# out_b by one matmul of two bias rows that opens each batch's output projection, instead of GpSimd's addition to the kept rows

## The chip, the cores and the metric

The kernel runs on one core of one Trainium2 chip. The metric is the device time of one execution in microseconds (us); before the change it is 657.81 us, the median of three runs (656.26 to 657.88).

## What the reference computes

A block over x of 16 batches, 512 rows and 128 columns. Two branches start from the same normalised rows: a recurrent mixer, which yields s, and a mixture of eight experts with two chosen for each row, which yields g. The result is x + s * silu(g). `out_b`, the subject of this change, is the bias of the mixer's last product.

```
xn = layernorm(x)
# mixer: a second norm, in_w, sigmoid gate, causal conv of 7 taps, linear recurrence, mix_w
u = norm(xn) @ in_w + in_b ;  g, v = split(u)
v = conv(v) + scan(v) @ mix_w + mix_b
s = xn + (sigmoid(g) * v) @ out_w + out_b
# experts: top 2 of 8 by xn @ Wr, softmax weights
f = sum over the two experts of  w * (silu(xn @ Wg) * (xn @ Wu)) @ Wd / sqrt(12)
out = x + s * silu(f)
```

All is float32; products that need more than one pass of the float32r form are made of three matmuls (high by high, high by low, low by high).

## The kernel before, in words

Each engine's program is written out by hand; semaphores join the engines, and nothing is scheduled by a planner.

**Start.** Rows are loaded, normalised, kept in `xn` (a record of 133 columns for each row, of which the first 128 are the row), and routed. GpSimd (POOL) builds constants and prepares the mixer's weights (L581 to L588), then scatters the rows of the first stage into `sorted_x` in HBM, in the order of their experts (L604, an indirect DMA for 128 rows and one choice). VectorE (DVE) computes meanwhile the rows' places; its last step is `rows` (L1111), for which POOL's first scatter waits.

**Main part.** 142 tiles of 128 sorted rows pass one after another through their expert. For each tile TensorE (PE) turns the rows (L1618), makes six matmuls for gate and up (L1470 to L1472, 512 columns each), turns the hidden rows (L1649) and makes the down product (L1659). SyncE (SP) loads each tile from `sorted_x` (L454). ScalarE (ACT) scales y (L847), and POOL scatters it to `y_tok` (L643). The tiles come in four stages, over 3, 4, 5 and 4 batches; the tiles of a stage can be loaded only when all rows of that stage have been scattered, and in the third and the last stage also eight scatters of blank rows (L619).

**Mixer beside the tiles.** Every eight tiles carry one batch of the mixer, cut into pieces that stand between the tile's steps on PE, ACT and DVE. The pieces that matter here: the taps of the convolution on DVE (`tap`, L1286), the output projection on PE (`out_product`, L1588, 16 short float32 matmuls into bank MC) and `s_out` on DVE (L1324), which adds the projection to the batch's rows in `xn`.

**out_b before.** POOL adds `out_bias`, spread over all partitions, to the kept rows of a batch (`add_out_bias`, L632), once for each batch, in POOL's queue ahead of the y scatters of every second group of four tiles. It waits until the batch's rows have been scattered and read. `s_out` waits for it by `s_bias`.

**Routing of the late stages.** The routing of the last two stages is done on DVE between the tiles. There DVE copies counts out of the bank in which PE turns the tiles (`copy_late_counts`, L1055), and PE's next turn waits for that copy (`s_copied`).

Of the kernel before, what the change touches and what calls it, by code (L numbers as in the profile page):

```python
# [5 lines left out]
def recurrent_moe_block(nc, x, gamma, beta, in_w, in_b, dw_w, dw_b, log_decay, mix_w, mix_b,  # L6
                        out_w, out_b, w_route, w_gate, w_up, w_down, out):
    F32, F32R, I32, U32 = mybir.dt.float32, mybir.dt.float32r, mybir.dt.int32, mybir.dt.uint32
    ALU, ACT, AX = mybir.AluOpType, mybir.ActivationFunctionType, mybir.AxisListType

    P = 128
    B, T, D = x.shape
# [5 lines left out]
    CB = H // P  # L18
    HB = HID // P
    S = T // P  # L20
# [66 lines left out]
    with ctx:  # L87
        def sb(name, shape, dt=F32):
            return ctx.enter_context(nc.sbuf_tensor(name, shape, dt))

        def sem(name):
            return ctx.enter_context(nc.semaphore(name))
# [8 lines left out]
        gated = sb("gated", [P, CB, T])  # L101
        blank_tiles = gated[:, :, :].rearrange("p c t -> p (c t)")[:, 0:BLANKS * REC] \
            .rearrange("p (j c) -> p j c", c=REC)
        out_bias = sb("out_bias", [P, D])
        ident = sb("ident", [P, P])
        route_w = sb("route_w", [P, E])
        rows = sb("rows", [P, TOPK, NS], U32)
# [33 lines left out]
        acc = acc_gates[:, 0:3 * T]  # L141
# [4 lines left out]
        inw_raw, mixw_raw = gates[:, 0:2 * H], gates[:, 2 * H:2 * H + CB * H]  # L146
        outw_raw = acc[:, 2 * T:2 * T + CB * D]
        inw_scaled = z[:, :]
        xn_t = [vpad[:, 0, 0:T], vpad[:, 1, 0:T]]
        tri_r = sb("tri_r", [P, 2, P], F32R)  # L150
        tri, ones_r = tri_r[:, 0, :], tri_r[:, 1, :]
# [46 lines left out]
        XT, GP, UP, HT, YP, MA, MB, MC = range(8)  # L198
        banks = [ctx.enter_context(nc.psum_tensor(f"bank{k}", [P, 512], F32)) for k in range(8)]
# [39 lines left out]
        s_scb = sem("batches_scattered")  # L239
# [22 lines left out]
        s_z = sem("z_ready")  # L262
# [12 lines left out]
        s_yl = sem("state_lo")  # L275
        s_mx = sem("mix_product")
        s_gv = sem("gated_sum")
        s_bias = sem("out_bias_added")
        s_o = sem("out_product")
        s_s = sem("s_ready")  # L280

# [28 lines left out]
                if self.n:  # L310
                    self.engine.wait_ge(self.counter, self.n)

        WEIGHT_STEPS = 6

        def experts_schedule(fori, step):

# [28 lines left out]
        def rows_by(q):  # L345
            n = B0[1] * S * TOPK
            for s, (first, end) in enumerate(ROW_QUADS, 1):
                share = min(max(q + 1 - first, 0), end - first)
                n += -(-STAGE_B[s] * S * TOPK * share // (end - first))
            return n  # L350
# [4 lines left out]
        def past(b, n=1):  # L355
            return not isinstance(b, int) or b >= n
# [4 lines left out]
        def x_of(b):  # L361
            return xn[:, bass.ds(b * S * REC, S * REC)] \
                .rearrange("p (j c) -> p j c", c=REC)[:, :, 0:D]

        def by_row(a):
            return a.rearrange("p (j d) -> p j d", d=D)
# [15 lines left out]
        def half(v, h):  # L382

            return v[:, h * S // 2:(h + 1) * S // 2]
# [13 lines left out]
        def _(sp):  # L398
# [20 lines left out]
            for dst, src in ((route_w[:, :], w_route),  # L419
                             (gamma_c, gamma.rearrange("(p a) -> p a", a=1)),  # L420
                             (beta_c, beta.rearrange("(p a) -> p a", a=1)),
                             (inb_c, in_b.rearrange("(c p) -> p c", p=P)),
                             (dww_c.rearrange("p (c k) -> p c k", c=CB),
                              dw_w.rearrange("(c p) k -> p c k", p=P)),
                             (dwb_c, dw_b.rearrange("(c p) -> p c", p=P)),
                             (mixb_c, mix_b.rearrange("(c p) -> p c", p=P)),
                             (ld_c, log_decay.rearrange("(c p) -> p c", p=P)),
                             (out_bias[:, :], out_b.rearrange("(a d) -> a d", a=1)
                              .to_broadcast([P, D]))):
                with nc.allow_non_contiguous_dma(reason="a few small parameters"):  # L430
                    sp.dma_start(dst, src).then_inc(s_params, 16)
# [115 lines left out]
        def _(pool):  # L547
# [18 lines left out]
            for n in range(len(PARTS)):  # L566
# [15 lines left out]
                                         scalar2=None, op0=ALU.mult))  # L582
            step(nc.gpsimd.tensor_scalar(out=outw[:, :, :].rearrange("p c n -> p (c n)"),
                                         in0=outw_raw, scalar1=0.5, scalar2=None, op0=ALU.mult))
            for raw, w in ((inw_scaled, inw[:, :, :]),
# [2 lines left out]
                step(nc.gpsimd.tensor_tensor(out=w[:, 1], in0=raw, in1=w[:, 0].bitcast(F32),  # L588
                                             op=ALU.subtract))
            assert step.n == WEIGHT_STEPS  # L590

            def stage_placed(s):
                pool.wait_ge(s_to, 7)
                pool.wait_ge(s_place, s + 1)
                pool.wait_ge(s_sig, TOPK * (s + 1))
                pool.wait_ge(s_xn, B0[s + 1])
# [27 lines left out]
                pool.wait_ge(s_sc[b % 2], 16 * TOPK * S * (b // 2 + 1))  # L624
                pool.sem_inc(s_scb, 1)

            def add_out_bias(b):

                pool.wait_ge(s_scb, b + 1)
                pool.wait_ge(s_z, S * (b + 1))  # L630
                v = x_of(b)
                nc.gpsimd.tensor_tensor(out=v, in0=v, in1=out_bias[:, :]  # L632
                                        .rearrange("p (j d) -> p j d", j=1)
                                        .to_broadcast([P, S, D]), op=ALU.add
                                        ).then_inc(s_bias, 1)

            def scatter_y(q):
                if q >= 2:
                    pool.wait_ge(s_ys[q % 2], 16 * QT * (q // 2))
                    pool.sem_inc(s_ysb, 1)  # L640
                for t in range(q * QT, min(q * QT + QT, TILES)):
                    pool.wait_ge(s_fye, t + 1)
                    pool.indirect_dma_start(  # L643
                        y_tok[0 if t < PT0[1] else 1],
                        bass.IndirectOffsetOnAxis(ap=to_row[:, t:t + 1], axis=0),
                        y_ring[:, t % RING * D:(t % RING + 1) * D], None
                        ).then_inc(s_ys[q % 2], 16)
# [7 lines left out]
            def add_x(b):  # L655
                pool.wait_ge(s_f[part_of(b)], nth(b))
                pool.wait_ge(s_xb[b % SLOTS], 16 * (b // SLOTS + 1))
                v = x_back(b)
                nc.gpsimd.tensor_tensor(out=v, in0=v, in1=y_rows(b)[:, :, 0, :], op=ALU.add
                                        ).then_inc(s_fin[part_of(b)], 1)  # L660
# [7 lines left out]
            for q in range(QUADS):  # L668
                for n in range(done, rows_by(q)):
                    scatter(n)  # L670
                done = max(done, rows_by(q))
                if q % 2 == 1 and q // 2 < B:
                    add_out_bias(q // 2)
                scatter_y(q)
                b = 2 * (q - FIN_QUAD)
                if 0 <= b - 2 < FIN_IN:
                    add_x(b - 2)
                    add_x(b - 1)
                if 0 <= b < FIN_IN:
                    sum_pairs(b)  # L680
                    sum_pairs(b + 1)
# [3 lines left out]
        def _(act):  # L685
# [25 lines left out]
            def make_z(b, j):  # L711
                if j == 0 and past(b):
                    act.wait_ge(s_zt, b)
                elif j == 0:
                    act.wait_ge(s_xn, 1)
                    act.wait_ge(s_n2, 2)
                    act.wait_ge(s_mws, WEIGHT_STEPS)
                act.activation(z[:, j * D:(j + 1) * D],
# [57 lines left out]
            def v_out(b, c):  # L776
                act.wait_ge(s_v, 2 * b + c + 1)
                if past(b):
                    act.wait_ge(s_yl, 2 * b + c - 1)
                else:  # L780
                    act.wait_ge(s_mw, 1)
                act.activation(vpad[:, c, PAD:PAD + T], banks[MA + c][:, :], ACT.Identity,
                               bias=bias_c[:, CB + c:CB + c + 1]).then_inc(s_ve, 1)

# [102 lines left out]
            for b in range(FIN_IN, B):  # L887
                for h in range(2):
                    act.wait_ge(s_f0[-1], half_nth(b, h))
                    v = half(y_rows(b), h)[:, :, 0, :]  # L890
# [3 lines left out]
        def _(dve):  # L894
# [6 lines left out]
                                      op0=ALU.mult, op1=ALU.add))  # L901
            for n in range(len(PARTS)):
                link(V.tensor_scalar(out=queue_0[:, n, :], in0=ramp, scalar1=-float(CAP[n]),
                                     scalar2=float(E * CAP[n]), op0=ALU.mult, op1=ALU.add),
                     wait=False)
                link(V.tensor_scalar(out=filled_0[:, n, :], in0=ramp, scalar1=-float(CAP[n] // P),
                                     scalar2=float(E * CAP[n] // P), op0=ALU.mult, op1=ALU.add),
                     wait=False)
# [410 lines left out]

            def s_out(b):  # L1320
                dve.wait_ge(s_o, b + 1)
                dve.wait_ge(s_bias, b + 1)
                v = x_of(b)
                V.tensor_tensor(out=v, in0=v, in1=by_row(banks[MC][:, :]), op=ALU.add  # L1324
                                ).then_inc(s_s, 1)
# [140 lines left out]
        def _(pe):  # L1466
            mm = nc.tensor.matmul
# [112 lines left out]
            def out_product(b):  # L1580
                pe.wait_ge(s_gv, 2 * b + 2)
                if is_batch(b + 1):
                    pe.wait_ge(s_zl, b + 2)
                else:
                    pe.wait_ge(s_s, b)
                for j in range(S):
                    for c in range(CB):
                        last = mm(banks[MC][:, j * D:(j + 1) * D],  # L1588
                                  gated[:, c, j * P:(j + 1) * P], outw[:, c, :],
                                  start=(c == 0), stop=(c == CB - 1))  # L1590
                last.then_inc(s_o, 1)

            def mixer_piece(b, n):
# [15 lines left out]
            z_turn(0)  # L1609
            pe.wait_ge(s_mws, WEIGHT_STEPS)  # L1610

# [87 lines left out]
```

## Time and profile before

| | |
|---|---|
| median of the runs | 657.81 us (656.26 to 657.88) |
| profiled execution, its own time | 659.55 us |
| its span, first to last instruction | 657.5 us |
| mean granted TensorE clock | 0.971 |
| busy: PE, PE's weight loads, DVE, ACT, POOL | 588.2, 512.4, 514.4, 402.4, 384.3 us |

Busy time is an average over parts of the program that have different limits: the engine that is busiest over the span need not be the one that others wait for in a given stretch. Matmuls overlap in a pipeline, so the time that one costs is read from the distance between starts, not from its own duration.

### The profile page before, as it was taken

The numbers are of one execution on the slowest core, as the hardware profiler recorded it, in microseconds if no ns is written. First come the engines' busy times: TensorE is split into PE (matmuls) and PEld (weight loads), VectorE is DVE, ScalarE is ACT, GpSimd is POOL, SyncE is SP. The second block draws the span as 40 slices with busy tenths as digits, with TensorE's granted clock in tenths as the row PEclk, the third lists the DMA queues.
The fourth block names the chain that finished last, engine by engine and source line by source line (L and its number), as shares of the span: only waits on it lengthen the run. The fifth ranks groups of instructions, "written<-read, shape, count | busy, mean of one in ns | idle before, by whom it ended". The sixth has DMA issues, their size and how long they took to land.

```text
span 657.5 us, 14324 instructions
## 1 busy us (share of the span) xinstructions
PE 588.2 (89%) x3610; PEld 512.4 (78%) x3611; DVE 514.4 (78%) x1165; ACT 402.4 (61%) x902; POOL 384.3 (58%) x352
## 2 busy tenths in 40 slices
PE   1976999989999993899999999999999999998970
PEld 1976788868888883778888888888888878787860
DVE  7779688878988882679887868788887888988535
ACT  3787477575756561476666667575766666464642
POOL 2476777733678776723676867733334345748660
PEclk9999999999999997799999999999999999899995
DMA  8991321211222211301211212111111422545546
GB/s 195 330 271 48 93 71 51 74 33 35 59 63 68 63 47 40 82 24 39 63 55 58 63 57 59 57 41 33 41 32 36 166 64 67 170 137 170 164 150 191
DMA packets 69048, 58.47 MB, mean 89 GB/s; under 512 B 10400, under 2 KB 59680, under 8 KB 68992
## 3 DMA queue, kind: packets, MB, share of 16 engines
q1 hardware_dynamic: 59840, 38.64, 22.0%
q0 software_dynamic: 9152, 19.13, 9.0%
q8 instruction: 29, 0.48, 0.3%
q14 instruction: 27, 0.22, 0.1%
HBM read 33.48 MB, written 24.26 MB: 88 GB/s over the span
## 4 chain that ended last, share of the span: by engine, by line
PE 51%; DVE 9%; issue 4%; DMA 3%; POOL 3%; ACT 1%; SPq 0%; DVEq 0%; POOLq 0%; ACTq 0%
PE bank L1659 12%; PE bank L1470 9%; PE bank L1472 9%; PE bank L1471 9%; PE bank L1649 6%; PE bank L1588 4%; DVE acc_gates L1286 2%; DVE work L1423 2%; PE bank L1618 1%; DVE vpad L1293 1%; POOL sorted_x L604 1%; DMA sorted_x<-xn,rows 1%; POOL sorted_x L619 1%; DMA dn_w<-y_tok 1%; POOL y_tok L643 1%
## 5 line engine op out<-in xcount | busy, mean ns | idle before, releaser
L643 POOL DMA_INDIRECT y_tok<-work,to_row x142 | 166.3, 1171 | 159.1 <-ACT work L847 134.6
L604 POOL DMA_INDIRECT sorted_x<-xn,rows x128 | 137.1, 1071 | 49.0 <-issue 38.1
L1286 DVE SCALAR_TENSOR_TENSOR acc_gates<-vpad,params,acc_gates 128x512 f32<-128x512 f32 (+1 forms) x192 | 158.4, 825 | 1.1
L1659 PE MATMUL bank<-dn_w,hid_t 128*128 x1136 | 150.5, 275 | 1.0 <-ACT work L847 0.7
L1659 PEld LDWEIGHTS bank<-dn_w,hid_t 128*128 128x128 f32 x1136 | 138.1, 192 | 1.7 <-issue 1.4
L1470 PE MATMUL bank<-gu_w,xhl 128*128 x284 | 126.3, 445 | 6.0 <-ACT work L873 3.7
L880 ACT ACTIVATE hid_t<-bank 128x512 f32<-128x512 f32 x142 | 84.5, 595 | 72.7 <-PE bank L1649 72.2
L1423 DVE TENSOR_TENSOR work<-work,bank 128x512 f32<-128x512 f32 x142 | 97.4, 686 | 30.5 <-PE bank L1472 18.9
L1472 PE MATMUL bank<-gu_w,xhl 128*128 x284 | 113.7, 400 | 0.0
L1471 PE MATMUL bank<-gu_w,xhl 128*128 x284 | 112.4, 396 | 0.0
L1361 DVE TENSOR_TENSOR xhl<-bank,xhl 128x128 fp32r<-128x128 f32 x142 | 40.8, 287 | 75.9 <-ACT xhl L838 75.2
L838 ACT ACTIVATE xhl<-bank 128x128 fp32r<-128x128 f32 x142 | 38.8, 273 | 91.2 <-PE bank L1618 91.2
L873 ACT ACTIVATE work<-bank 128x512 f32<-128x512 f32 x142 | 84.6, 596 | 15.4 <-PE bank L1472 11.9
L1649 PE MATMUL bank<-ident,work 128*128 128x128 f32 x568 | 86.0, 274 | 0.1
L1649 PEld LDWEIGHTS bank<-ident,work 128*128 128x128 f32 x568 | 70.9, 142 | 17.6 <-issue 0.9
L1470 PEld LDWEIGHTS bank<-gu_w,xhl 128*128 128x128 f32 x284 | 54.1, 191 | 21.2 <-issue 11.7
L1472 PEld LDWEIGHTS bank<-gu_w,xhl 128*128 128x128 f32 x284 | 54.0, 190 | 12.5
L1471 PEld LDWEIGHTS bank<-gu_w,xhl 128*128 128x128 f32 x284 | 54.6, 192 | 6.0
L847 ACT ACTIVATE work<-bank,w_slot 128x128 f32<-128x128 f32 (+1 forms) x142 | 51.9, 365 | 4.0 <-PE bank L1659 3.0
L1618 PE MATMUL bank<-ident,work 128*128 128x128 f32 x142 | 39.3, 277 | 16.2 <-DMA work<-sorted_x 11.1
L1293 DVE TENSOR_TENSOR_SCAN vpad<-params,vpad 128x512 f32<-128x512 f32 x32 | 40.2, 1256 | 0.4
L1479 PE MATMUL bank<-ident,xn 128*128 128x128 f32 x64 | 17.4, 430 | 24.8 <-DMA out_bias<-in_L_attn_out_b_dram 14.5
(164 smaller groups left out, 908.5 us busy)
## 6 DMA issues: line engine op xcount, KB each, us to landing
work<-sorted_x SPq DMA_DIRECT2D x142, 66.5 KB, 1.9
y<-y_tok SPq DMA_DIRECT2D x12, 512.0 KB, 5.2
xn<-in_L_attn_x_dram SPq DMA_DIRECT2D x8, 512.0 KB, 7.0
y<-in_L_attn_x_dram SPq DMA_DIRECT2D x16, 256.0 KB, 3.2
out_dram<-y SPq DMA_DIRECT2D x12, 256.0 KB, 2.3
y_tok<-work,to_row POOLq DMA_INDIRECT x142
gu_w<-in_L_ffn_Wg_dram SPq DMA_DIRECT2D x8, 256.0 KB, 6.5
gu_w<-in_L_ffn_Wu_dram SPq DMA_DIRECT2D x8, 256.0 KB, 6.1
```

The costliest lines, as they stand in the source:

```text
L604: pool.indirect_dma_start(sorted_x[part_of(b)], bass.IndirectOffsetOnAxis(ap=rows[:, k, t:t + 1], axis=0), records[:, t, :], None).then_in ...
L643: pool.indirect_dma_start(y_tok[0 if t < PT0[1] else 1], bass.IndirectOffsetOnAxis(ap=to_row[:, t:t + 1], axis=0), y_ring[:, t % RING * D: ...
L847: act.activation(y_ring[:, bass.ds(t % RING * D, D)], banks[YP][:, 0:D], ACT.Copy, scale=w_slot[:, bass.ds(t, 1)]).then_inc(s_fye, 1)
L873: act.activation(silu_h[:, k % 2, :], banks[GP][:, :], ACT.Silu).then_inc(s_fs, 1)
L880: act.activation(hid_t[:, (k - 1) % 2, :], banks[HT][:, :], ACT.Copy).then_inc(s_fht, 1)
L1286: V.scalar_tensor_tensor(out=a, in0=vpad[:, c, k:k + T], scalar=dww_c[:, c * K + k:c * K + k + 1], in1=a, op0=ALU.mult, op1=ALU.add).then_ ...
L1423: V.tensor_tensor(out=h, in0=h, in1=banks[UP][:, :], op=ALU.mult).then_inc(s_fh, 1)
L1470: mm(out_ps, stat[0], mov[0], start=start, stop=False)
L1471: mm(out_ps, stat[0], mov[1], start=False, stop=False)
L1472: return mm(out_ps, stat[1], mov[0], start=False, stop=stop)
L1649: last = nc.tensor.transpose(banks[HT][:, n * P:(n + 1) * P], silu_h[:, par, n * P:(n + 1) * P], ident[:, :])
L1659: last = mm(banks[YP][:, 0:D], hid_t[:, par, n * P:(n + 1) * P], dn_w[:, bass.ds(w + n * D, D)], start=(n == 0), stop=(n == HB - 1))
```

## The change

The projection's accumulation in bank MC is opened by a matmul that writes out_b into all 512 columns: the stationary tile `first_two` has ones in its first two rows and zeros elsewhere, and the moving tile `bias_rows` has in row 0 the float32r part of out_b and in row 1 what is left of it, repeated for the four row blocks. The 16 projection matmuls then accumulate onto it. `add_out_bias` goes. POOL builds the two tiles once at the start, in six instructions behind the weights' preparation; the loaded out_b moves into a part of `acc` that is free then. `s_out` now waits for the scatter of its batch's rows itself.

```diff
         outw_raw = acc[:, 2 * T:2 * T + CB * D]
         inw_scaled = z[:, :]
+        out_bias, bias_lo = (acc[:, 2 * T + n * D:2 * T + (n + 1) * D] for n in (2, 3))
...
             assert step.n == WEIGHT_STEPS
+            bias = Linked(pool, s_bias)
+            bias(nc.gpsimd.tensor_tensor(out=first_two[:, :], in0=ident[:, 0:1]
+                                         .to_broadcast([P, P]), in1=ident[:, 1:2]
+                                         .to_broadcast([P, P]), op=ALU.add), wait=False)
+            bias(nc.gpsimd.tensor_copy(bias_rows[:, 0, :], out_bias))
+            bias(nc.gpsimd.tensor_tensor(out=bias_lo, in0=out_bias,
+                                         in1=bias_rows[:, 0, :].bitcast(F32), op=ALU.subtract))
+            bias(nc.gpsimd.tensor_scalar(out=bias_lo, in0=bias_lo, scalar1=ident[:, 1:2],
+                                         scalar2=None, op0=ALU.mult), wait=False)
+            bias(nc.gpsimd.tensor_scalar(out=out_bias, in0=bias_rows[:, 0, :].bitcast(F32),
+                                         scalar1=ident[:, 0:1], scalar2=None, op0=ALU.mult))
+            bias(nc.gpsimd.tensor_tensor(
+                out=bias_rows[:, :, :], in0=out_bias.rearrange("p (a d) -> p a d", a=1)
+                .to_broadcast([P, S, D]), in1=bias_lo.rearrange("p (a d) -> p a d", a=1)
+                .to_broadcast([P, S, D]), op=ALU.add))
+            assert bias.n == BIAS_STEPS
...
-            def add_out_bias(b):
-
-                pool.wait_ge(s_scb, b + 1)
-                pool.wait_ge(s_z, S * (b + 1))
-                v = x_of(b)
-                nc.gpsimd.tensor_tensor(out=v, in0=v, in1=out_bias[:, :]
-                                        .rearrange("p (j d) -> p j d", j=1)
-                                        .to_broadcast([P, S, D]), op=ALU.add
-                                        ).then_inc(s_bias, 1)
...
-                if q % 2 == 1 and q // 2 < B:
-                    add_out_bias(q // 2)
                 scatter_y(q)
...
                     act.wait_ge(s_mw, 1)
+                    act.wait_ge(s_bias, BIAS_STEPS)
...
                 dve.wait_ge(s_o, b + 1)
-                dve.wait_ge(s_bias, b + 1)
+
+                dve.wait_ge(s_scb, b + 1)
...
                     pe.wait_ge(s_s, b)
+                if not past(b):
+                    pe.wait_ge(s_bias, BIAS_STEPS)
+                mm(banks[MC][:, :], first_two[:, :],
+                   bias_rows[:, :, :].rearrange("p j d -> p (j d)"), start=True, stop=False)
                 for j in range(S):
                     for c in range(CB):
                         last = mm(banks[MC][:, j * D:(j + 1) * D],
                                   gated[:, c, j * P:(j + 1) * P], outw[:, c, :],
-                                  start=(c == 0), stop=(c == CB - 1))
+                                  start=False, stop=(j == S - 1 and c == CB - 1))
                 last.then_inc(s_o, 1)
```

On PE, at the end of the seventh tile of eight, stood the down product (`dn_w`), the projection (`outw`, one row for eight matmuls of the program) and the turn of the next tile (`work`):

```order
L1649 MATMUL bank<-ident,work 128x128 x4
L1659 ISA
L1659 MATMUL bank<-dn_w,hid_t 128x128
L1588 MATMUL bank<-outw,gated 128x128 x8
L1618 MATMUL bank<-ident,work 128x128
```

After the change one matmul of 512 columns stands between the down product and the projection, and everything behind it stands one place later:

```order
L1662 MATMUL bank<-ident,work 128x128 x4
L1672 ISA
L1672 MATMUL bank<-dn_w,hid_t 128x128
L1597 MATMUL bank<-bias_rows,first_two 128x512
L1601 MATMUL bank<-outw,gated 128x128 x8
L1631 MATMUL bank<-ident,work 128x128
```

On POOL, behind the last step of the weights' preparation, stood at once the scatters of the first two stages, then additions between the y scatters:

```order
L588 TENSOR_TENSOR mixw<-acc_gates,mixw 128x512
L604 DMA sorted_x<-xn,rows 66432x133 x40
L643 DMA y_tok<-work,to_row 14208x128 x4
L604 DMA sorted_x<-xn,rows 66432x133 x16
L632 TENSOR_TENSOR xn<-xn,out_bias 128x4x128
L643 DMA y_tok<-work,to_row 14208x128 x8
```

After the change six instructions stand ahead of the first scatter, and no addition stands between the y scatters:

```order
L591 TENSOR_TENSOR mixw<-acc_gates,mixw 128x512
L595 TENSOR_TENSOR first_two<-ident 128x128
L598 CAST bias_rows<-acc_gates 128x128
L599 TENSOR_TENSOR acc_gates<-acc_gates,bias_rows 128x128
L601 TENSOR_SCALAR acc_gates<-acc_gates,ident 128x128
L603 TENSOR_SCALAR acc_gates<-bias_rows,ident 128x128
L605 TENSOR_TENSOR bias_rows<-acc_gates 128x512
L623 DMA sorted_x<-xn,rows 66432x133 x40
L652 DMA y_tok<-work,to_row 14208x128 x4
L623 DMA sorted_x<-xn,rows 66432x133 x16
L652 DMA y_tok<-work,to_row 14208x128 x20
```

## Rows read from the trace of the kernel before

**Rows 1.** Windows: busy us of each engine (count) in a middle stretch, clock, DMA.

```profile
330.00:360.00 30.00, 30.00 (x195) 26.45 (x195) 24.15 (x50) 19.66 (x45) 20.62 (x20) 1.00 0.21 60
```

**Rows 2.** Timeline of PE at the third stage's first tile: start us, us [idle before <-releaser].

```profile
263.68 0.48 PE L1618 MATMUL bank<-ident,work 128*128 128x128 f32 x1 [11.11 <-DMA work<-sorted_x]
```

**Rows 3.** Timeline of all engines at the first copy of late counts.

```profile
129.35 2.10 DVE L1286 SCALAR_TENSOR_TENSOR acc_gates<-vpad,params,acc_gates 128x512 f32<-128x512 f32 x1
...
129.70 1.19 POOL L632 TENSOR_TENSOR xn<-xn,out_bias 128x512 f32<-128x512 f32 x1
...
131.38 0.48 DVE L1055 COPY y<-bank 128x320 f32<-128x320 f32 x1
...
131.95 0.30 PE L1618 MATMUL bank<-ident,work 128*128 128x128 f32 x1 [1.82 <-issue]
```

**Rows 4.** Timelines of DVE and PE at the second copy; windows, clock behind POOL's busy time.

```profile
271.89 1.99 DVE L1286 SCALAR_TENSOR_TENSOR acc_gates<-vpad,params,acc_gates 128x512 f32<-128x512 f32 x1
...
274.31 0.30 PE L1618 MATMUL bank<-ident,work 128*128 128x128 f32 x1 [1.61 <-issue]
...
276.04 0.63 PE L1471 MATMUL bank<-gu_w,xhl 128*128 x1
276.46 0.63 PE L1472 MATMUL bank<-gu_w,xhl 128*128 x1
...
275.00:279.00 4.00, 4.00 (x18) 3.47 (x17) 2.68 (x6) 1.78 (x4) 1.92 (x2) 0.57 0.18 53
```

**Rows 5.** Timelines of DVE and PE late in the program.

```profile
558.87 1.87 DVE L1286 SCALAR_TENSOR_TENSOR acc_gates<-vpad,params,acc_gates 128x512 f32<-128x512 f32 x2
...
565.43 1.87 DVE L1381 SCALAR_TENSOR_TENSOR weighed<-mask,work 128x8 f32<-128x8 f32 x1
...
568.11 0.49 PE L1470 MATMUL bank<-gu_w,xhl 128*128 x1 [1.23 <-DVE work L1423]
```

**Rows 6.** Timeline of PE behind two down products.

```profile
245.49 1.06 PE L1659 MATMUL bank<-dn_w,hid_t 128*128 x8
246.30 0.48 PE L1470 MATMUL bank<-zhl,inw 128*128 128x512 f32 x1
...
247.09 0.27 PE L1618 MATMUL bank<-ident,work 128*128 128x128 f32 x1
...
299.77 1.06 PE L1659 MATMUL bank<-dn_w,hid_t 128*128 x8
300.66 1.95 PE L1588 MATMUL bank<-outw,gated 128*128 128x128 f32 x16
```

**Rows 7.** Lines view: busy us, mean ns of one | idle before; projection's weight loads.

```profile
L1588 PEld LDWEIGHTS bank<-outw,gated 128*128 128x128 f32 x256 | 29.9, 192 | 0.0
```

**Rows 8.** Lines view: POOL's additions.

```profile
L632 POOL TENSOR_TENSOR xn<-xn,out_bias 128x512 f32<-128x512 f32 x16 | 20.3, 1266 | 1.9 <-POOLq L625 1.6
```

**Rows 9.** Timeline of POOL before the third stage's first tile.

```profile
169.75 0.96 POOL L643 DMA_INDIRECT y_tok<-work,to_row  x1 [2.25 <-ACT work L847]
...
203.64 1.20 POOL L632 TENSOR_TENSOR xn<-xn,out_bias 128x512 f32<-128x512 f32 x1
205.01 1.72 POOL L643 DMA_INDIRECT y_tok<-work,to_row  x1 [0.17 <-issue]
...
258.65 0.96 POOL L619 DMA_INDIRECT sorted_x<-blank,blank_at  x1 [0.30 <-issue]
```

**Rows 10.** The taps' line: duration ns min/median/max, first and last start us.

```profile
L1286 DVE SCALAR_TENSOR_TENSOR acc_gates<-vpad,params,acc_gates x192: 735/745/2098, 84.5 to 596.0; 128x512 f32<-128x512 f32 x162, 128x512 f32 x30
```

**Rows 11.** Timelines of POOL and DVE at the start.

```profile
22.40 1.27 POOL L588 TENSOR_TENSOR mixw<-acc_gates,mixw 128x512 fp32r<-128x512 f32 x1
31.92 1.20 POOL L604 DMA_INDIRECT sorted_x<-xn,rows  x1 [8.25 <-DVE rows L1111]
...
22.96 0.82 DVE L997 TENSOR_TENSOR y<-y,params 128x96 f32<-128x96 f32 x1
...
25.27 0.26 DVE L997 TENSOR_TENSOR y<-y,params 128x96 f32<-128x96 f32 x1
```

More of the change, by code:

```diff
@@ L103, in recurrent_moe_block @@
             .rearrange("p (j c) -> p j c", c=REC)
-        out_bias = sb("out_bias", [P, D])
+        bias_rows = sb("bias_rows", [P, S, D], F32R)
+        first_two = sb("first_two", [P, P], F32R)
         ident = sb("ident", [P, P])
@@ L277, in recurrent_moe_block @@
         s_gv = sem("gated_sum")
-        s_bias = sem("out_bias_added")
+        s_bias = sem("bias_rows_steps")
         s_o = sem("out_product")
@@ L311, in wait @@
                     self.engine.wait_ge(self.counter, self.n)
-        WEIGHT_STEPS = 6
+        WEIGHT_STEPS, BIAS_STEPS = 6, 6
         def experts_schedule(fori, step):
@@ L427, in _ @@
                              (ld_c, log_decay.rearrange("(c p) -> p c", p=P)),
-                             (out_bias[:, :], out_b.rearrange("(a d) -> a d", a=1)
+                             (out_bias, out_b.rearrange("(a d) -> a d", a=1)
                               .to_broadcast([P, D]))):
```

## The prediction

> **What bounds the kernel now.** I first read the windows: in a middle stretch PE is busy in all of its 30 us, while DVE has 24 and POOL 21 [rows 1]. A busy PE can still be waiting inside its pipeline, so I next read PE's timeline: behind a down product the starts follow each other without an idle piece [rows 6]. So in the middle each column that PE is given is paid. Third, I looked for the places where PE does wait. The largest is at the first tile of the third stage: 11.11 us for its load, up to 263.68 [rows 2]. Two more are waits of 1.82 and 1.61 us, which the view puts down to "issue"; by the code PE's turn waits there for DVE's copy of late counts [rows 3, 4]. Others lie late, where PE waits for DVE itself [rows 5]. Last I followed these waits back to DVE and POOL, where the additions stand.
>
> **What the new matmul costs.** One matmul of 512 columns for each of 16 batches. This trace has no such matmul alone, but three in the same kind of place (behind a down product, ahead of a float32 matmul): from the down product's start at 245.49 to the turn at 247.09 are 1.60 us, with three matmuls of 512 columns between; where a float32 matmul follows the down product at once, it starts 0.89 us behind it (299.77 to 300.66) [rows 6]. (1.60 - 0.89) / 3 = 0.237 us each, their weight loads included, or 16 x 0.237 = 3.8 us in all. The other end: a weight load lasts 0.192 us and lies under the matmul before it [rows 7]; if the load of `first_two` and the projection's first load both came into the open, a batch would cost 0.237 + 2 x 0.192 = 0.62 us. I take 0.237, since its rows have the same neighbours.
>
> Where it counts: five of the 16 projections lie ahead of 263.68. That tile's start is set by POOL's scatters, not by PE, so these five only eat into the 11.11 us [rows 2]. The other eleven are paid: 11 x 0.237 = **+2.6 us**.
>
> **What the freed additions give back.** They took POOL 20.3 us, 1.27 us each [rows 8]. POOL isn't the bound in most of the span, so most of that returns nothing: the cover is PE's own work. Three places return something.
>
> First, the load at 263.68. POOL last waits for ACT at 169.75; from there to the last scatter of blank rows at 258.65 its instructions stand one behind the other, and the tile's load follows them [rows 9]. One addition lies in that run, at 203.64; the next scatter starts 1.37 us later, and the 0.30 us that stand ahead of every scatter would stay: -1.07. The run's beginning follows PE: earlier by what the wait at 131.95 loses (-1.35, next paragraph), later by the two projections before it (+0.47) and by what the start loses (+1.1, below). Together **-0.85 us** for the end of the wait.
>
> Second, the copies. A tap on DVE takes 0.745 us in the median [rows 10]. At 129.35 one takes 2.10, while POOL's addition runs from 129.70; the copy behind it starts at 131.38, and PE, idle for 1.82 us, turns at 131.95 [rows 3]. At 271.89 it is 1.99 us for the tap, and PE's turn comes at 274.31 after 1.61 us [rows 4]. Without additions the taps lose 1.35 and 1.25 us, and so do PE's waits. The first is in the sum above; the second is **-1.25 us**.
>
> The Trainium skill bears on this: "SBUF — State Buffer", section "Who interferes with whom", says that a DVE instruction with two SBUF inputs and a GpSimd instruction that reads SBUF exclude each other, and that the one which issues first keeps the port for its whole length. The trace agrees on who is in the way: a tap has two such inputs. It differs on who wins: the tap at 129.35 started 0.35 us ahead of the addition and was still the one that was held [rows 3]. By the page's order that tap would have kept its 0.745 us, the addition's going would return nothing there, and the time would be that of the third rival below.
>
> Third, the late stretches. Two additions lie there. Two taps in a row take 1.87 us at 558.87, where 2 x 0.745 = 1.49 is usual: 0.38 us. And POOL's instructions that stay come earlier when an addition goes, and hold another DVE instruction than `weighed`, an instruction of 8 columns that takes 1.87 us at 565.43; PE waits 1.23 us behind it [rows 5]. Between 0.3 and 1.0 us for each of the two places. I take 0.5, nearer to the overlap that can be read directly: **-1.0 us**.
>
> **What the start costs.** POOL's six new instructions stand between 23.7 (22.40 + 1.27) and the first scatter, ahead of which POOL idles 8.25 us [rows 11]. The last of them is as wide as the one at 22.40, 1.27 us; five are a quarter as wide, at most 0.4 us each by an estimate from that row. So they end by 27, and POOL's own time is hidden by that idle time; without this cover it would be 3.3 us. But DVE's chain to `rows` runs beside them, and an instruction of it took 0.82 us under POOL's at 22.40, against 0.26 for the same line later [rows 11]. That chain sets POOL's first scatter, and all routing behind it. It could cost nothing, if POOL's instructions miss DVE's two-input ones, and 2.0 if all hit. I take 1.1, the wide one holding one instruction for most of its length; it is used above.
>
> **Waits moved.** `s_out` now waits on DVE for its batch's scatters. The addition waited for the same, earlier, in POOL's queue, so I cost it at nothing. ACT's and PE's new wait for the bias rows lies just ahead of the first taps, at 84.5 [rows 10], with the bias rows done by 27: nothing.
>
> **The clock.** Behind the 1.61 us wait matmuls start 0.42 us apart (276.04, 276.46), and the granted clock between 275 and 279 is 0.57 in the mean, a mix of its upper level and its lower one (1.2 GHz) [rows 4]. That lost 0.43 x 4 = 1.7 us. With a wait of 1.61 - 1.25 = 0.36 us the clock may stay up. Whether it falls there in every execution isn't shown: the profiled one lies at 659.55, 1.74 above the median. I take half, -0.85.
>
> **The sum.** +2.6 - 0.85 - 1.25 - 1.0 = -0.5, with the clock -1.35 us: 659.55 - 1.35 = 658.2 for the profiled execution, and 657.8 - 1.4 = 656.4 for the median, which I forecast. A difference under 0.3%, about 2.0 us, can't be told from none with this kernel: no change reaches from 655.8 to 659.8.
>
> **Rivals.**
> - *More returns.* The start costs nothing (-1.1), the late places give 1.0 each (-1.0), the clock stays up (another -0.85): 656.4 - 2.95 = 653.5; with two of the three about 654.4. For it: PE's late wait of 1.23 us is that large. Against it: three guesses, all of one sign. Chance 0.24.
> - *The weight loads show (slower).* Place: PE, between down product and projection. At 0.62 us a batch instead of 0.237, eleven batches add 11 x 0.384 = 4.2: 660.6. It decides from 0.55 us a batch, where the eleven outweigh -1.4 and add 2.0. Against it: the 0.237 has its loads in it [rows 6]. Chance 0.08.
> - *Nothing returns (slower).* DVE's long taps have another cause: no -1.35, no -1.25, no late gain, no clock. Then 2.6 + 0.47 + 1.1 - 1.07 = +3.1: 660.9. Against it: long taps and additions fall together [rows 3], and the median tap isn't long [rows 10]. Chance 0.08.
> - *The forecast*, chance 0.60: 656.4, itself between 654.6 and 658.4, by the start (0.9 to 1.1 either way), the late places and the clock (0.85 either way).
>
> **The numbers.** Faster by over 0.3%: nearly all of the first rival and a quarter of the forecast, 0.38. Slower by over 0.3%: most of the second and third rival, 0.13. Within: 0.49. The range leaves out the outer part of the first rival and the far halves of the second and third: 653.8 to 660.2.
>
> **What would show it.** In the profile of the changed kernel: projection and down product 0.23 to 0.24 us further apart; no tap over 1 us before 500 us; the two waits for the copies near 0.5 and 0.4 us; POOL's run to the third stage shorter by one addition, and that stage's first tile up to 1 us earlier; `rows` about 1 us later. The prediction is wrong if PE pays more than 0.3 us for a batch, if the long taps stay, or if the third stage's tile starts no earlier.

## The result, and the profile after

The changed kernel takes 652.54 us (median of 6, 651.65 to 654.46); the kernel before took 657.75 beside it (6 runs). The ratio is 0.9927 [0.9903, 0.9951]: 0.7% faster. The forecast was 656.4 and the range began at 653.8, so the time lies below the range. In a second comparison the ratio was 0.9949 [0.9929, 0.997] and the time 654.9 us, inside the range; the two intervals overlap, and together they say 0.5 to 0.7%. The first profile of the changed kernel has 654.46 us of its own, a span of 652.7 and a mean granted clock of 0.979; before it was 659.55, 657.5 and 0.971.

First the middle of the program, where nothing was expected to come back. Windows of the changed kernel: busy us and count of PE, PE's loads, DVE, ACT and POOL, then clock, DMA share, GB/s.

```profile
330.00:360.00 30.00, 30.00 (x194) 26.35 (x193) 23.99 (x48) 20.14 (x45) 19.74 (x18) 1.00 0.21 60
```

POOL and DVE have a little less to do than in [rows 1], and PE is as full as it was. So each batch pays for its new matmul. The timeline of PE behind two down products, seven batches apart, shows the price:

```profile
295.80 1.06 PE L1672 MATMUL bank<-dn_w,hid_t 128*128 x8
296.61 0.48 PE L1597 MATMUL bank<-bias_rows,first_two 128*128 128x512 f32 x1
296.93 1.95 PE L1601 MATMUL bank<-outw,gated 128*128 128x128 f32 x16
...
511.67 0.48 PE L1597 MATMUL bank<-bias_rows,first_two 128*128 128x512 f32 x1
```

The projection starts 1.13 us behind the down product (295.80 to 296.93); in [rows 6] it was 0.89. That is 0.24 us for the matmul with its weight load. A batch lasts (511.67 - 296.61) / 7 = 30.72 us now, and lasted 30.53 before (300.66 to 514.34, seven batches), so about 0.20 of it reaches the end.

Next the places where PE waited. The timeline of PE in the changed kernel at the four turns and products that [rows 2] to [rows 5] show for before:

```profile
131.45 0.30 PE L1631 MATMUL bank<-ident,work 128*128 128x128 f32 x1 [0.51 <-issue]
262.06 0.48 PE L1631 MATMUL bank<-ident,work 128*128 128x128 f32 x1 [10.14 <-DMA work<-sorted_x]
271.57 0.30 PE L1631 MATMUL bank<-ident,work 128*128 128x128 f32 x1 [0.45 <-issue]
564.90 0.52 PE L1479 MATMUL bank<-gu_w,xhl 128*128 x1 [0.45 <-DVE work L1432]
```

The waits for the two copies fell from 1.82 and 1.61 us to 0.51 and 0.45, the late one from 1.23 to 0.45, and the third stage's first tile starts 1.62 us earlier. The reason stands in DVE's timeline (the taps ahead of the two copies, `weighed`):

```profile
128.95 0.74 DVE L1294 SCALAR_TENSOR_TENSOR acc_gates<-vpad,params,acc_gates 128x512 f32<-128x512 f32 x1
270.38 0.75 DVE L1294 SCALAR_TENSOR_TENSOR acc_gates<-vpad,params,acc_gates 128x512 f32<-128x512 f32 x1
562.95 1.13 DVE L1390 SCALAR_TENSOR_TENSOR weighed<-mask,work 128x8 f32<-128x8 f32 x1
```

and in the view of the taps' line (ns min/median/max, first and last start):

```profile
L1294 DVE SCALAR_TENSOR_TENSOR acc_gates<-vpad,params,acc_gates x192: 737/744/1799, 85.0 to 591.2; 128x512 f32<-128x512 f32 x162, 128x512 f32 x30
```

The taps that took 2.10 and 1.99 us in [rows 3, 4] take 0.74 and 0.75. The median is that of [rows 10]; the longest are fewer, and none over 1 us lies before 551.

The start of the changed kernel, POOL and DVE:

```profile
25.92 1.27 POOL L605 TENSOR_TENSOR bias_rows<-acc_gates 128x512 fp32r<-128x512 f32 x1
25.98 1.32 DVE L1040 TENSOR_TENSOR picked<-y 128x96 fp32r<-128x96 f32 x1
32.56 1.20 POOL L623 DMA_INDIRECT sorted_x<-xn,rows  x1 [5.37 <-DVE rows L1119]
```

The wide one of POOL's new instructions holds one DVE instruction for its whole length, and the first scatter comes 0.64 us later than in [rows 11].

Where the 4.85 us went can be read by setting the starts of the same tiles side by side (PE's turns, from the timelines of both kernels; after minus before, us):

```
place                                   before    after   difference
first tile                               69.60    70.25     +0.65
tile behind the first copy              131.95   131.45     -0.50
third stage's first tile                263.68   262.06     -1.62
tile behind the second copy             274.31   271.57     -2.74
two tiles on                            282.36   278.37     -3.99
ahead of the first late wait            561.22   559.12     -2.10
two tiles on                            574.58   569.85     -4.73
behind the second late wait             607.36   602.33     -5.03
near the end                            626.14   621.29     -4.85
```

The 2.63 us at the first late wait have three parts. The wait itself gave 1.23 - 0.45 = 0.78. Another 0.37 came ahead of it: the tile's turn at 565.46 stands at 562.99 now, 2.47 earlier where the turn before it was 2.10 earlier. There DVE's two taps in a row, 1.87 us in [rows 5], take 1.52:

```profile
556.74 1.52 DVE L1294 SCALAR_TENSOR_TENSOR acc_gates<-vpad,params,acc_gates 128x512 f32<-128x512 f32 x2
```

The last part, 1.5 us, no wait explains, and neither does one explain the 1.25 us between the second copy and two tiles on. At both places the kernel before has a stretch at TensorE's lower clock level. One of them is in [rows 4]; the other, from 568.7 to 572.1, the prediction never looked at.

### The profile page after: what moved, and what is told of

The parts are those of the page before. It is cut to its first block, busy times and chain, and to the rows that moved or that the text cites. A ratio compares the mean times of both kernels' runs of the same rounds, so it can differ in the third digit from the quotient of the medians.

```text
span 652.7 us, 14330 instructions
## 1 busy us (share of the span) xinstructions
PE 588.1 (90%) x3626; PEld 513.2 (79%) x3627; DVE 503.1 (77%) x1165; ACT 402.8 (62%) x902; POOL 367.6 (56%) x342
## 4 chain that ended last, share of the span: by engine, by line
PE 51%; DVE 9%; issue 4%; POOL 3%; DMA 3%; ACT 1%; SPq 0%; DVEq 0%; POOLq 0%; ACTq 0%
PE bank L1672 12%; PE bank L1479 9%; PE bank L1481 9%; PE bank L1480 9%; PE bank L1662 6%; PE bank L1601 4%; DVE acc_gates L1294 2%; DVE work L1432 2%; PE bank L1631 1%; DVE vpad L1301 1%; POOL sorted_x L623 1%; DMA sorted_x<-xn,rows 1%; POOL sorted_x L638 1%; DMA dn_w<-y_tok 1%; POOL y_tok L652 1%
## 5 line engine op out<-in xcount | busy, mean ns | idle before, releaser
L623 POOL DMA_INDIRECT sorted_x<-xn,rows x128 | 138.8, 1085 | 46.2 <-issue 37.8
L1294 DVE SCALAR_TENSOR_TENSOR acc_gates<-vpad,params,acc_gates 128x512 f32<-128x512 f32 (+1 forms) x192 | 148.7, 775 | 1.1
```

Of the source, the lines that this page charges most:

```text
L623: pool.indirect_dma_start(sorted_x[part_of(b)], bass.IndirectOffsetOnAxis(ap=rows[:, k, t:t + 1], axis=0), records[:, t, :], None).then_in ...
L1294: V.scalar_tensor_tensor(out=a, in0=vpad[:, c, k:k + T], scalar=dww_c[:, c * K + k:c * K + k + 1], in1=a, op0=ALU.mult, op1=ALU.add).then_ ...
```

## The experiments

What needed to be told apart: my theory that the additions cost by what they hold up on DVE at three kinds of place (copies, POOL's run, late), against the clock as the missing part, and against the matmul or the preparation having another price. "Additions back" means POOL adds zeros to the kept rows where it once added out_b, with `s_out` waiting for it; the opening matmul stays, so the output is the same.

**All the additions, without the rest of the change undone.**

```diff
+        ADDED = range(16)
+            nc.gpsimd.memset(zeros[:, :], 0.0).then_inc(s_zero, 1)
+                    if q // 2 in ADDED:
+                        add_zeros(q // 2)
```

> All 16 additions come back in POOL's queue, of zeros instead of out_b, while the opening matmul stays: the time of the matmul and of the start alone. Theory (additions hold DVE where PE or POOL's run waits for it): nothing returns and the price is paid, 657.75 + 11 x 0.235 + 0.47 + 0.65 = 661.5 us, with the long taps of before at the copies. Rival A (freed POOL time returns evenly, some 0.5 us for each addition): the same sum, 661. Rival B (the projection is quicker by another way, the additions do nothing): 652.5.

Measured: 658.22 us, ratio 1.0015 [0.9994, 1.0037]. The additions cost (1.0015 - 0.9927) x 657 = 5.8 us, and the expectation of 661.5 was too high. Its profile has two stretches at the lower clock (134.9 to 138.3 and 274.8 to 278.2) but none at 569, behind a wait of 1.23 us, and a short landing ahead of the third stage (last section).

**No out_b at all.** The kernel before without its additions and without a matmul; the bias is left out of the computation.

```diff
-                if q % 2 == 1 and q // 2 < B:
-                    add_out_bias(q // 2)
-                dve.wait_ge(s_bias, b + 1)
+                dve.wait_ge(s_scb, b + 1)
```

> The kernel before without the additions and without any matmul in their place: out_b is left out. Theory: the changed kernel's 652.5 less 11 x 0.235 for the matmuls, 0.47 for the two ahead of POOL's run and 0.65 at the start: 649.0. If a matmul cost 0.6 us with its weight loads in the open: 643 to 645. If it cost nothing: 651.9.

Measured: 650.21 us, 0.989 [0.9863, 0.9918]. Without a new matmul the additions' going gives back 0.011 x 657 = 7.2 us, where the prediction's terms for it add up to 1.07 + 1.35 + 1.25 + 1.0 + 0.85 = 5.5. It is 1.2 us above the 649.0 expected.

**Which additions?** The same kernel as the first experiment, with some of them: those of batches 1 and 5 (beside the copies), of 14 and 15 (late), of 3 (in POOL's run), and the eleven others.

```diff
-        ADDED = range(16)
+        ADDED = (1, 5)
```

> Two additions of zeros come back, for batches 1 and 5, which before stood under the taps ahead of DVE's copies of late counts. Theory: 652.5 + 1.35 (first copy, by POOL's run to the third stage) + 1.16 (second copy) = 655.0, and up to 1.7 more if the granted clock falls again behind the second: 655.0 to 656.7; two taps of about 2.0 us. Rival A (freed POOL time, evenly): 653.5.

> Two additions of zeros come back, for batches 14 and 15, late in the program. Theory: they make POOL's later additions late, which then hold DVE's small instructions longer: +0.9 and +0.5, and up to 1.7 if the granted clock falls behind the wait of 1.2 us: 653.9 to 655.6. Rival A (freed POOL time, evenly): 653.5, with no clock drop.

> One addition of zeros comes back, that of batch 3, inside POOL's unbroken run of scatters ahead of the third stage. Theory: the run ends 1.07 us later and so does the wait of the third stage's first tile: 653.6. Rival A: 653.0. If the run doesn't set the end of that wait: 652.5.

> Eleven additions of zeros come back: all but those of batches 1 and 5 (copies), 3 (POOL's run to the third stage), 14 and 15 (late). Theory: they hold DVE or POOL only where PE has work meanwhile: 652.5, at most 0.5 off. Rival A (freed POOL time returns evenly, 0.5 us each): 658.

Measured: copies 654.19 us, 0.9944 [0.9921, 0.9967]; late 654.64, 0.9964 [0.9947, 0.9981]; run 653.8, 0.994 [0.9916, 0.9963]; the eleven others 651.98, 0.9923 [0.99, 0.9945]. Eleven of the sixteen additions cost nothing that can be measured, although their trace has taps of 1.8 to 2.0 us at 364, 447 and 478: between 285 and 528 PE has no wait over 0.4 us that such a tap could have lengthened. The run's addition is seen at work in the timelines of its kernel, DVE then POOL:

```profile
203.66 2.41 DVE L1319 TENSOR_TENSOR_SCAN vpad<-params,vpad 128x512 f32<-128x512 f32 x1
203.77 1.20 POOL L656 TENSOR_TENSOR xn<-xn,zeros 128x512 f32<-128x512 f32 x1
```

PE waits 0.75 us at 207.5 behind that scan (which takes 1.22 us in the changed kernel), and the tiles behind it start 1.0 us later than in the changed kernel, as expected. By medians the parts cost 1.1, 2.4, 0.9 and -0.3 us against the first comparison, 4.1 in all, and the whole 5.8; by the intervals each of these differences is uncertain by some 2 us, and the copies' time lies below the 655.0 to 656.7 expected. By the turns of its profile the late pair costs 1.6 us behind the third stage's first tile. None of the parts' profiles has a stretch at the lower clock behind one of these waits; the whole's has two (below).

**The matmul and the preparation by themselves.** The opening matmul twice in each batch; and, in another kernel, `out_b` loaded ahead of the other small parameters, with POOL's six new instructions in its idle time ahead of the mixer's weights.

```diff
-                mm(banks[MC][:, :], first_two[:, :],
-                   bias_rows[:, :, :].rearrange("p j d -> p (j d)"), start=True, stop=False)
+                for end in (True, False):
+                    mm(banks[MC][:, :], first_two[:, :],
+                       bias_rows[:, :, :].rearrange("p j d -> p (j d)"), start=True, stop=end)
```

> The opening matmul is made twice for each batch; the second overwrites the first. Theory (0.235 us for one matmul, the five ahead of the third stage hidden but for two that shift POOL's run): 652.5 + 11 x 0.235 + 0.47 = 655.6. If PE had slack there: 652.5. If each cost 0.6 us: 660.

```diff
+            sp.dma_start(out_bias, out_b.rearrange("(a d) -> a d", a=1)
+                         .to_broadcast([P, D])).then_inc(s_outb, 16)
...
+            pool.wait_ge(s_const, 2)
+            pool.wait_ge(s_outb, 16)
...
+            bias = Linked(pool, s_bias)
```

> out_b is loaded first of the small parameters, and POOL makes the two bias tiles in its idle time ahead of the mixer's weights instead of beside DVE's routing. Theory (the start loses 0.65 us where POOL's instructions hold DVE's): 651.9, with rows ready 0.6 us earlier. Rival: they hold DVE's statistics there instead, 652.5.

Measured: twice 655.43 us, 0.9967 [0.9953, 0.998], so 2.6 us for a second set of matmuls, where 11 x 0.237 = 2.6 was the price and 0.62 us a batch would have been 6.8; by turns, from the third stage's first tile to the end, it is 2.7. Early preparation 651.07 us, 0.9908 [0.989, 0.9927]: the fastest that computes the whole, though its interval overlaps that of the changed kernel. POOL's timeline of it:

```profile
13.27 1.26 POOL L595 TENSOR_TENSOR bias_rows<-acc_gates 128x512 fp32r<-128x512 f32 x1
31.07 1.20 POOL L627 DMA_INDIRECT sorted_x<-xn,rows  x1 [7.98 <-DVE rows L1123]
```

The wide instruction is over long before DVE's chain to `rows`, and the first scatter comes at 31.07 instead of 32.56.

**The same programs once more.** Are the lower-clock stretches set by the program, or do they come and go?

> The kernel before, unchanged, profiled once more. Its first profile has two stretches of 3.4 us at the lower clock (275.2 to 278.6 and 568.7 to 572.1) that cost about 1.7 us each, and a wait of 11.11 us at the third stage's first tile. Theory A, both differ between executions: another number of such stretches, or at other places, and a wait of 8 to 9 us or of about 11; the profiled time by these alone between 655 and 660. Theory B, the program sets both: stretches at the same two places, a wait of about 11 us, and a time within 1 us of 659.5.

> The changed kernel, unchanged, profiled once more; its first profile (654.46) has no 3.4 us stretch at the lower clock and a wait of 10.14 us at the third stage's first tile. Theory A: no such stretch again, since no wait of PE there is over 0.9 us, and a wait of 7.5 us (time near 652) or of 10 us (near 654.4). Theory B: 10 us and 654.4 again. Median 652 to 653 by both.

> The kernel before without the addition of out_b and without the new matmul (out_b is left out of the computation), once more, beside the changed kernel on the same chip. 16 matmuls of 0.23 us, of which eleven are paid, and a start that is 0.7 later make the changed kernel 2.6 + 0.7 + up to 0.5 slower than this: theory A, 649.0 here where the third stage's wait is short and 650.2 or more where it is 10.5 us; theory B, 650.2 in all executions within 0.7.

> The changed kernel with all 16 POOL additions back (of zeros), once more, beside the changed kernel on the same chip. Its first profile has stretches at the lower clock at 134.9 and 274.8, none at 569. Theory A: waits of PE of 1.2 to 1.9 us stand at 133, 274 and 569 again, and one to three of them are followed by such a stretch, not always the same; median 657 to 659. Theory B: 134.9 and 274.8 again, 658.2.

Measured: the kernel before 657.16 us, 0.999 [0.997, 1.0009]; the changed one 654.9, 0.9949 [0.9929, 0.997]; without out_b 651.03, 0.9889 [0.9865, 0.9912]; all additions back 661.06, 1.0035 [1.0017, 1.0052]. Windows of the kernel before in its second profile, and then of the changed kernel at the same places of the program:

```profile
275.10:278.50 3.40, 3.40 (x12) 2.75 (x12) 1.83 (x5) 0.97 (x4) 1.92 (x2) 0.50 0.20 61
568.60:572.10 3.50, 3.48 (x8) 2.81 (x9) 3.50 (x5) 0.41 (x1) 2.27 (x2) 0.51 0.33 95
```

```profile
271.80:275.20 3.40, 3.38 (x22) 2.90 (x23) 2.28 (x5) 2.08 (x5) 1.69 (x2) 1.00 0.23 62
565.10:568.50 3.40, 3.39 (x21) 2.99 (x22) 3.40 (x5) 1.74 (x5) 2.17 (x2) 1.00 0.36 102
```

The same two stretches again before, at a clock of 0.50 (1.2 GHz), and none after. PE starts 12 matmuls in the first one, where it starts 22 at the upper level. For the clock theory B holds in the profiles, though likely not in all executions (next section): the same program had its stretches at the same places in both of its profiles, also with all additions back (135 and 275, then 134 and 277) and without out_b (none). For the wait at the third stage's first tile theory A holds: 11.11 and 10.33 us before, 10.14 and 8.98 after, 7.59 and 10.0 with all additions back. The medians of the changed kernel and of that with all additions came out higher than either theory had them; against the kernel before, the distance of these two is again 0.0086 x 657 = 5.7 us.

**The two stretches, each with its own wait.** The kernel before, with no new matmul and without the addition of batch 5, of 14 and 15, or of all three; out_b is left out of those batches.

```diff
+        LEFT_OUT = (5,)
-                    add_out_bias(q // 2)
+                    if q // 2 not in LEFT_OUT:
+                        add_out_bias(q // 2)
```

> The kernel before with one addition fewer, that of batch 5 beside the second copy (out_b is left out of that batch). PE's wait near 274 falls from 1.6 to 1.8 us to about 0.45. Theory, the lower-clock stretch stands behind that wait: 275.2 to 278.6 goes, 568.7 to 572.1 stays, and the profile is 1.25 + 1.3 to 1.5 = 2.6 to 2.8 us shorter, ratio 0.996. Rival, the stretch has another cause: it stays at 275, and 1.25 us go, ratio 0.998.

> The kernel before with two additions fewer, those of batches 14 and 15 (out_b is left out of these batches). PE's wait near 568 falls from 1.23 to about 0.45, and near 603 from 1.01 to 0.78. Theory: 568.7 to 572.1 at the lower clock goes, 275.2 to 278.6 stays, and the end is 0.8 + 1.9 + 0.5 = 3.2 us earlier, ratio 0.995. Rival, the stretch has another cause: it stays, and 1.3 us go, ratio 0.998.

> The kernel before without the additions of batches 5, 14 and 15 (out_b is left out of these). Theory: both lower-clock stretches go, 2.7 + 3.2 = 5.9 us, ratio 0.991, that is 3 of 16 additions carry most of the 7.2 us that leaving out all 16 returned. Rival: both stretches stay, 2.5 us, ratio 0.996.

Measured: 654.96 us, 0.9957 [0.994, 0.9975]; 655.26, 0.996 [0.9947, 0.9974]; 653.64, 0.9938 [0.9917, 0.9958]. Windows of the three kernels, at the second copy and at the first late wait, of the second one also at the first copy:

```profile
272.00:276.00 4.00, 3.62 (x24) 2.94 (x23) 2.74 (x7) 2.59 (x7) 2.48 (x3) 1.00 0.23 72
565.50:568.90 3.40, 3.40 (x9) 2.66 (x10) 3.40 (x5) 0.22 (x1) 2.36 (x2) 0.50 0.37 105
```

```profile
133.10:136.50 3.40, 3.40 (x14) 2.91 (x13) 2.14 (x4) 1.31 (x3) 1.60 (x2) 0.50 0.16 53
276.50:279.90 3.40, 3.40 (x13) 2.81 (x12) 1.94 (x5) 1.03 (x3) 1.92 (x2) 0.50 0.20 63
568.80:572.20 3.40, 3.40 (x22) 2.97 (x22) 3.40 (x5) 1.69 (x5) 2.23 (x2) 1.00 0.35 104
```

```profile
272.00:276.00 4.00, 3.62 (x24) 3.05 (x24) 2.77 (x7) 2.62 (x6) 2.79 (x3) 1.00 0.27 74
564.00:567.40 3.40, 3.35 (x20) 2.92 (x21) 3.40 (x5) 1.71 (x5) 2.13 (x2) 1.00 0.34 97
```

In the one profile of each kernel, each stretch goes when its own wait goes, and the other stays: the theory holds, the rival falls. The price is less clean. By turns, taking the late additions away gave back 2.7 us at the first late wait (0.74 of it the wait, 0.35 the taps ahead of it), and taking that of batch 5 away 1.9 from the third stage's first tile to two tiles behind the second copy. By medians all three give 0.62% or 4.1 us; the theory's 5.9 lies just outside the interval (up to 0.83%, 5.5 us), the rival's 2.5 outside at the other end (0.42%, 2.8 us). And one result was not foreseen: without the late additions a stretch stands at 133.1, behind a wait of 1.82 us that has none in the kernel before.

## Why the prediction was wrong

- **The step that failed: the clock**, "I take half, -0.85". The mechanism was right and the size was not. The profile that the sum was made against has a second stretch, at 568.7, in the very place whose wait was priced among the late ones; the windows were read around the second copy only, so the sum had this stretch at nothing. In the first pair of profiles the two are worth 1.25 and 1.5 us, in the second pair 1.46 and 1.6: 2.8 to 3.0 instead of 0.85. The runs that take away one wait or the other show that the stretches hang on them.
- **The halving** was less of a fault than it looks by the two profiles. Of the 95 executions of the kernel before that ran beside the experiments, 14 have a mean clock of 0.980 or more, which no profile with such a stretch reaches (0.976 at most), and a median of 656.3 us; 37 have 0.974 or less, as the two profiles have (0.971, 0.974), and a median of 658.7. So the kernel before most likely has executions without one or both of the two stretches, and its profiles are of those that have both. The mean clock tells this only roughly, since every profile has two more stretches at the lower level, 6.8 to 13.7 us around the third stage's first tile and 15.9 to 19.8 us at the end. How much of the 2.8 us a median execution has stays uncertain: minus_both returned 4.1 us where its terms add up to 5.9 with both stretches and to 2.5 with none.
- **The late places**, -1.0: 0.37 us from the taps ahead of the first wait (0.38 was read), 0.78 from the wait, 0.5 at the second (-5.03 against -4.73, with one matmul's 0.2 paid between), so -1.6; the late pair put back cost as much, with no stretch at the lower clock. Right in kind and short: at the first place the overlap and the wait both return, where the sum took little more than the overlap.
- **The copies**, -1.35 and -1.25: the waits fell by 1.31 and 1.16 us. Right. The eleven other additions cost nothing, which the prediction had put down to the cover of PE's own work; that is shown by adds_rest.
- **The third stage's first tile**, -0.85: it came 1.62 and 1.23 us earlier in the two pairs. The addition in POOL's run alone gives 1.0 (predicted 1.07). The rest hangs on the start and on a landing that the prediction didn't count, since it read POOL's run as unbroken: behind the last token scatter POOL waits 4.18 us before and 3.68 after, in the second pair 3.51 and 2.14 (last section).
- **The start**, +1.1: +0.64 in the first profile and +1.38 in the second. Over the nine profiles that have POOL's new instructions in their place the first scatter starts at 32.54 to 33.30, mean 32.74, against 31.82 to 31.95 without them: +0.85. One wide instruction holding one DVE instruction, as assumed.
- **The matmul**, 0.237 us each and 2.6 in all: 0.24 between down product and projection, 0.20 in the batch's period, so 11 x 0.20 = 2.2 paid, and 2.6 for a second set. Right, and the rival with bare weight loads is out.

With the measured terms the sum for the profiled pair is +2.2 - 1.62 - 1.16 - 1.25 - 0.37 - 0.78 - 1.5 - 0.5 = -5.0, against -4.85 read at the last turns. The rival "more returns" had the side and two of its three reasons (the start did cost something); it too knew one stretch only, and ended at 653.5. The rival "nothing returns" fell with the taps: all additions back bring 2.04 us at 129.8 and 1.98 at 271.4.

The Trainium skill, "SBUF — State Buffer", section "Who interferes with whom", says that which of the two blocks the other is decided by the order of issue. That one holds the other the traces bear out; the order they do not, again: the scan at 203.66 began 0.11 us ahead of the addition and took 2.41 us instead of 1.22.

**What stays open.** In the seventeen profiles 19 waits of PE of 1.2 to 1.9 us stand at the first copy, the second or the first late place. Behind 11 of them the granted clock falls to its lower level at most 1.3 us on, behind 8 it doesn't (1.82 us at 132.0 in the kernel before, 1.23 us at 564 with only the late additions back). Behind the shorter waits at these places, up to 0.94 us, it never does. What decides among the longer ones isn't settled; the same program had it at the same places in both of its profiles, while the mean clocks of its other executions suggest that it isn't so in all.

## What to carry over

Work taken from an engine that isn't the bound returns only at the few places where its neighbour's next instruction ends a wait of the bound engine: here 5 of 16 equal instructions carried all of it that could be measured. Where such a wait falls, read the granted clock behind every one of them, through the whole span, before pricing it; at the late place the clock took 1.5 us behind a wait that gave back 0.78. And a preparation of a few microseconds is put where nobody's chain runs beside it, which moved the first scatter by 1.5 us.

## What the runs showed of the hardware

POOL waits for the landing of its last token scatter ahead of the third stage, and the lengths of this wait fall in two groups. POOL's timeline, of the kernel before, of the changed one and then of the one with eleven additions back:

```profile
249.40 0.95 POOL L619 DMA_INDIRECT sorted_x<-blank,blank_at  x1 [4.18 <-DMA sorted_x<-xn,rows]
```

```profile
243.39 0.96 POOL L623 DMA_INDIRECT sorted_x<-xn,rows  x1 [0.30 <-issue]
248.02 0.96 POOL L638 DMA_INDIRECT sorted_x<-blank,blank_at  x1 [3.68 <-DMA sorted_x<-xn,rows]
```

```profile
242.45 1.07 POOL L628 DMA_INDIRECT sorted_x<-xn,rows  x1 [0.31 <-issue]
245.66 0.96 POOL L643 DMA_INDIRECT sorted_x<-blank,blank_at  x1 [2.13 <-DMA sorted_x<-xn,rows]
```

In seven of the seventeen profiles the wait is 2.13 to 2.18 us, in ten 3.3 to 4.2, and the changed kernel has had both (3.68, then 2.14). The difference, 1.1 to 2.0 us, goes into the wait at the third stage. Both first profiles that the sums above compare have the long one.

What goes with it can be read from the DMA packets of the traces. Each profile has one transfer of 16 KB there on the queue that the page names `instruction`. In the ten long cases it starts 1.4 to 1.85 us behind the start of that scatter, and the scatter's last packet starts 2.8 to 3.7 us behind it; in the seven short ones the transfer starts 2.3 to 2.9 us behind, when all of the scatter's packets have started (by 2.0 us). No experiment was made to move the transfer: that it is the cause is argued and not shown.

The long wait stands in all seven profiles of kernels without the opening matmul, and in three of the ten with it. So a part of what the change gives in the median, at most these 1.1 to 2.0 us, can lie here, and no experiment separates it from the other terms.
